# A decoder layer on eight cores: all integer-weight copies on ScalarE, projections by high parts with tile 1 in its own PSUM pair, and a new order

## The chip, the cores and the metric

The kernel runs on the 8 cores of one Trainium2 chip, as one program with different data. A core has TensorE (PE), VectorE (DVE), ScalarE (ACT), GpSimd (POOL) and SyncE (SP), which here only issues DMAs. The metric is the device time of the slowest core, in microseconds; the median of three runs of the kernel before is 209.36 us.

## What is computed

One decoder layer, three residual blocks, for 4 sequences of 512 tokens with 512 channels. Cut to what matters:

```
x = x + attn(layernorm(x))      # q,k,v = x@W + b; rotary; feature map sin/cos(R q/|q|);
                                # mixes the heads of one token; @Wo + bo
x = x + expert(layernorm(x))    # two int8 linears: scale by s, round to +-127,
                                # integer product, rescale; silu(gate)*up between them
x = x + ffn(layernorm(x))       # weights are lut[idx], 16 values; silu(gate)*up, down
```

Each core owns 256 of 512 tokens of one sequence for the last part, and half of the heads for all 512 tokens in the attention.

## The kernel before, in words

**Tiles and stages.** Tokens go in 4 tiles of 128 (2 own tiles at the end); channels in KD = 4 blocks of 128. Each float32 matrix product is three f16 products, high by high, high by low and low by high (`product`, L985). In order of time a core does:

- Start: x is loaded, normalized (`stats`, `shift`, `norm`), transposed on PE (`xT`, L1038) and split by ACT into a high part and by DVE into a low part (`xsplit`, L617, L781). The projection weights (4 loads of 512 KB, `w_load`, L439) are split likewise (`weights`, L610 and L761; the bias L606 and L771).
- Projections (`qkv`): for each tile, 4 steps of 6 products of 512 columns into two PSUM banks, fb 0 and 1, and two bias products (L1061). ACT then reads them out three times (`q_out` L630, `v_out` L636, `square` L623), and only then does the next tile start, in the same two banks.
- Attention, per tile: rotation on POOL and DVE (`turned` L533 and L796, `sum` L514), length (L786, and the power on POOL, L524), `rot` (L802, L807), `proj` on PE (L1071, L1072), `whole` (ACT, L642), `part` (DVE, L811), `sine` (L646), `score` (PE, L1083), `masked` (L820), `mix` (PE, L1094), `o_high` (L650), `o_low` (L824). The values go out to DRAM and back in another layout (`v_spill` L424, `v_fill` L432); `mix` waits for them. Then `wo` (L1105, then L985) and `x1` (L836).
- Quantization, twice (r = 0 and 1): peaks are transposed on PE, ratio and factors are computed, spread over partitions (`spread`, L1002), x and weights multiplied (L893, L900, and POOL L546), their row maxima taken (L910), steps and inverses (L917, L921), rounded on ACT (`round_x`, `round_w`, L663), transposed on PE (`x_T`, `w_T`, L1136), copied out of PSUM (`x_copy` on ACT, L670; `w_copy` of tiles 0 and 1 on DVE, L927, of tiles 2 and 3 on ACT, L676) and multiplied (`product`, L1154).
- The last block (`gate`, `up`, `down`, all L985).

**The filler.** Beside all this the 33 chunks of the last block's weights are made from their indices: an index load (`index`, L409), a compaction on ACT (`compact`, L583), a round through DRAM (`spill`: ACT L588 out, SP L417 back in four copies), four `features` per pair of chunks on DVE (L749), four `decode` steps of 8 matmuls per chunk on PE (L994), then the high part (ACT), the `remainder` on PE (L1028) and the low part (L601, L831). They may run at any time before their use, and fill PE beside the other work.

**What sets the order.** Each engine runs a list that is written out by hand: `MERGE` has a string per engine, one letter per step, and `STEPS` says which steps a letter stands for, in turn; `order(engine)` expands it. An engine does nothing out of that order, so a step that waits holds up all behind it, on SP too, where waits stand ahead of DMA issues. In the lists of before:

- SP loads x0, x1, then all projection weights and biases, then x2, x3, and the first two index loads between them; `v_spill.3` stands behind `spill.4` and `side.1`, `side2.3` behind `spill.8`.
- ACT's `v_out.3` stands behind `sine.2`.
- DVE does `stats.3` after `length.0`, and features 4.1 and 4.2 ahead of `o_low.3`.
- PE does decode 0.0 to 1.3 after `proj.0`, and 15.3 is the last decode step ahead of `product.0`; `x_T.0` stands between 13.3 and 14.1. Decode 27.3 is the last step ahead of the first gate product.

Semaphores tell an engine that its input is there; `qkv_ready` counts tiles, `wqT_done` and `wqT_done_act` count copied weight tiles on either engine.

Of the kernel before, what the change touches and what calls it, by code (L numbers as in the profile page):

```python
# [59 lines left out]
QUARTERS = P // R  # L60
FB_BANKS = 3
# [24 lines left out]
    "PE": (
        "ttIIIIIIItItIIIIQxxxxxxxxFIIIUIQxFWxxxxxxxFUQxFxxxxWUQxFxxxWUxFxxxWxxFxZZZZxxFxxxxFxxxxxxF6xxxFxFxx!xxxxFxxxF)"
        "xx)`xx`xFx)x``)|++x++xFxxxxFxx6xxxxFxxxxF!xxFxxxxxxx)xF``xx``x|+)Fxx+xxxxxxxxx=xx=xxxxxx~d~d~d~~'edded~'~dxxxx"
        "xxxxxxxxxxxxxxxx~e'd~ed~'de~d'e'e'e'eee'''"
# [45 lines left out]
def numbers(first, second=None):  # L135
# [20 lines left out]
    "I": ("qkv", numbers(TILES, KD)), "J": ("square", numbers(TILES)), "K": ("q_out", numbers(TILES)),  # L156
# [29 lines left out]
def decoder_kernel(nc, xperm, xnat, side, sideT, ctx_w, ctxT, wqkv, bqkv, wo, bo, rmat, lut, indices,  # L186
                   cosN, sinN, mask, ident, quarter, solve, flip, out):
    with ExitStack() as ctx:
# [90 lines left out]
        def quant_buffers(home):  # L279
# [27 lines left out]
        qk_psum = fbf[:, 0:NQK]  # L307
        v_psum = fbf[:, NQK:NQKV]
# [30 lines left out]
            sem("qkv_ready"), sem("sq_ready"), sem("q_ready"), sem("v_ready"), sem("sum_ready"), sem("n2_ready"), sem("rn_ready"))  # L339
# [18 lines left out]
        wqT_done_act = sem("wqT_done_act")  # L358
# [199 lines left out]
        def _(act):  # L558
# [13 lines left out]
            def step(kind, b, m):  # L572
# [45 lines left out]
                elif kind == "square":  # L618

                    act.wait_ge(qkv_ready, n)  # L620
                    if n > 1:
                        act.wait_ge(sum_ready, n - 1)
                    nc.scalar.activation(sq, qk_psum, ACT.Square).then_inc(sq_ready, 1)  # L623
                elif kind == "q_out":

                    act.wait_ge(qkv_ready, n)
# [3 lines left out]
                    nc.scalar.activation(q, qk_psum, ACT.Copy).then_inc(q_ready, 1)  # L630
# [345 lines left out]
        def _(pe):  # L976
# [31 lines left out]
            def step(kind, b, m):  # L1008
# [271 lines left out]
```

## Time and profile before

| what | value |
|---|---|
| median of 3 runs (lowest, highest) | 209.36 us (208.88, 210.06) |
| the profiled execution, its own time | 209.62 us |
| its span on the slowest core, core 0 | 207.8 us |
| spans of the other cores | 202.6 to 207.1 us |
| PE busy on core 0 | 178.9 us, 86% |
| DVE, ACT, POOL busy | 147.4, 103.0, 61.0 us |

The profile is one execution, read on core 0. A span runs from the first to the last instruction; the time of the execution is 1.8 us longer. A busy time is that of the union of an engine's instructions; a PE that issues slowly because it waits between two matmuls can still count as busy, as ends of matmuls are modelled. In rows of the timeline the first number is the start, the second how long the group took, then engine, line, operation, what is written and read, the count, and in brackets how long the engine had been idle and what ended that.

### The profile page before, as it was taken

Reading aid. Unit: us, or ns where it says so; the run is one execution under the profiler, and the core shown is the slowest. Engines: PE = TensorE matmul, PEld = TensorE weight load, DVE = VectorE, ACT = ScalarE, POOL = GpSimd, SP = SyncE. Lnnn points to the kernel's source line nnn. Section 1 sums busy time; section 2 is a strip of 40 time slices with the busy share of each in tenths; the row PEclk is TensorE's granted clock in tenths of the full one; section 3 lists DMA queues with packets and bytes.
Section 4 is the critical chain, followed back from the end, with each engine's and each line's share of the span. In section 5 each row is a group of like instructions: output and inputs, shape, how many; then the busy total and the mean of one; then the engine's idle time right before and its main releaser. Section 6 shows DMA issues by size and latency. Waiting matters only on the chain.

```text
span 207.8 us, 5466 instructions; the slowest of 8 cores (202.6 to 207.8 us)
## 1 busy us (share of the span) xinstructions
PE 178.9 (86%) x2278; PEld 97.0 (47%) x2280; DVE 147.4 (71%) x281; ACT 103.0 (50%) x176; POOL 61.0 (29%) x55
## 2 busy tenths in 40 slices
PE   0049697999998969989868999999999999999994
PEld 0034253445555534434423434444378776477741
DVE  2178379999999959989999789999926361703202
ACT  2193556654975622285758767686635121223200
POOL 4200499999970000220470001500202110402110
PEclk9999999999999999999995799999999999999999
DMA  5894189978676665998594321700520410000002
GB/s 158 246 310 141 22 178 295 285 230 262 150 210 166 140 234 192 279 290 302 102 282 174 113 92 58 271 6 0 188 95 28 125 40 3 3 0 0 3 0 101
DMA packets 20531, 30.00 MB, mean 144 GB/s; under 512 B 6615, under 2 KB 10840, under 8 KB 20506
## 3 DMA queue, kind: packets, MB, share of 16 engines
q1 hardware_dynamic: 18058, 27.52, 44.2%
q10 hardware_dynamic: 2448, 2.13, 3.1%
q8 instruction: 18, 0.29, 0.6%
q14 instruction: 7, 0.06, 0.1%
HBM read 26.46 MB, written 3.18 MB: 143 GB/s over the span
## 4 chain that ended last, share of the span: by engine, by line
PE 45%; DVE 28%; DMA 11%; ACT 7%; issue 5%; SPq 2%; DVEq 0%; ACTq 0%
PE fb L985 17%; PE cb L994 13%; DVE features L749 9%; PE qb L985 7%; DMA region<-wqkv 4%; DMA idx_raw<-indices 4%; DMA idx_rep<-idx_scr 4%; DVE small L910 2%; PE fb L994 2%; DVE home L937 1%; DVE region L811 1%; PE qb L1094 1%; PE qb L1083 1%; PE cb L1028 1%; ACT home L663 1%
## 5 line engine op out<-in xcount | busy, mean ns | idle before, releaser
L994 PE MATMUL cb<-features,table 128*32 128x512 fp8e5 (+1 forms) x864 | 55.2, 386 | 3.2 <-issue 1.6
L749 DVE TENSOR_SCALAR features<-idx_rep,flip_sb 128x2048 uint16<-128x2048 uint16 (+2 forms) x68 | 49.6, 763 | 4.9 <-PE cb L994 4.7
L994 PEld LDWEIGHTS cb<-features,table 128*32 128x32 f16 x864 | 21.5, 97 | 27.4 <-issue 8.6
L985 PE MATMUL fb<-wqkv_h,xnT 128*128 128x512 f16 x64 | 20.9, 394 | 3.6 <-ACT home L623 1.9
L583 ACT ACTIVATE idx_code<-idx_raw 128x1024 uint8<-128x1024 int32 (+2 forms) x17 | 17.2, 1019 | 8.2 <-DMA idx_raw<-indices 8.2
L964 DVE TENSOR_TENSOR sil<-sil,fb 128x256 f32<-128x256 f32 (+1 forms) x11 | 4.6, 420 | 22.5 <-PE fb L985 21.9
L551 POOL TENSOR_TENSOR home<-sil,home 128x256 f16<-128x256 f32 (+1 forms) x11 | 7.5, 686 | 43.2 <-ACT home L570 43.2
L524 POOL TENSOR_TENSOR rn<-rn,mhalf 128x24 f32<-128x24 f32 x4 | 17.6, 4394 | 0.1
L496 POOL TENSOR_TENSOR rstdq<-rstdq,mhalf 128x1 f32<-128x1 f32 x6 | 4.1, 690 | 39.7 <-DVE rstdq L712 39.7
L985 PE MATMUL qb<-down,home 128*128 128x512 f16 (+1 forms) x66 | 15.6, 379 | 0.0
L985 PE MATMUL fb<-xnT,gate_h 128*128 128x256 f16 (+1 forms) x88 | 15.0, 273 | 0.0
L985 PE MATMUL fb<-xnT,up_h 128*128 128x256 f16 (+1 forms) x88 | 15.0, 273 | 0.0
L1038 PE MATMUL qb<-id,xa 128*128 128x128 f32 x16 | 3.4, 352 | 12.9 <-ACT xa L564 12.9
L985 PE MATMUL fb<-wqkv_l,xnT 128*128 128x512 f16 x32 | 12.6, 395 | 0.0
L985 PEld LDWEIGHTS fb<-wqkv_h,xnT 128*128 128x128 f16 x64 | 6.4, 101 | 12.7 <-issue 3.9
L697 ACT ACTIVATE sil<-fb 128x256 f32<-128x256 f32 (+1 forms) x11 | 4.2, 382 | 16.3 <-PE fb L985 15.7
L994 PE MATMUL fb<-features,table 128*32 128x512 fp8e5 x192 | 12.1, 380 | 0.0
L985 PE MATMUL fb<-xnT,up_l 128*128 128x256 f16 (+1 forms) x44 | 12.0, 273 | 0.0
L985 PE MATMUL fb<-xnT,gate_l 128*128 128x256 f16 (+1 forms) x44 | 12.0, 273 | 0.0
L538 POOL TENSOR_TENSOR small<-small,phalf 128x4 f32<-128x4 f32 x2 | 3.5, 1752 | 28.0 <-DVE small L880 28.0
L533 POOL TENSOR_TENSOR region<-region,sin_sb 128x384 f32<-128x384 f32 x8 | 10.5, 1333 | 2.6 <-ACT region L630 2.4
L570 ACT ACTIVATE home<-sil 128x256 f16<-128x256 f32 (+1 forms) x11 | 4.4, 413 | 12.0 <-DVE sil L964 12.0
(157 smaller groups left out, 343.7 us busy)
## 6 DMA issues: line engine op xcount, KB each, us to landing
idx_raw<-indices SPq DMA_DIRECT2D x31, 256.0 KB, 5.5
idx_rep<-idx_scr SPq DMA_DIRECT2D x15, 512.0 KB, 5.3
region<-wqkv SPq DMA_DIRECT2D x4, 512.0 KB, 9.0
idx_scr<-idx_code ACTq DMA_DIRECT2D x15, 128.0 KB, 3.2
xa<-xperm SPq DMA_DIRECT2D x4, 256.0 KB, 6.6
home<-wo SPq DMA_DIRECT2D x4, 256.0 KB, 5.4
xa<-xnat SPq DMA_DIRECT2D x4, 256.0 KB, 4.4
home<-sideT SPq DMA_DIRECT2D x4, 256.0 KB, 5.9
```

The source lines that it names most:

```text
L496: nc.gpsimd.tensor_tensor(rstd2[a][:, t:t + 1], rstd2[a][:, t:t + 1], mhalf[:, 0:1], ALU.pow).then_inc(rstd_ready[a], 1)
L524: nc.gpsimd.tensor_tensor(rn[:, m % 2], rn[:, m % 2], mhalf[:], ALU.pow).then_inc(rn_ready, 1)
L533: last = nc.gpsimd.tensor_tensor(half(qsin, a), half(q, 1 - a), half_row(sin_sb, m, a), ALU.mult)
L551: nc.gpsimd.tensor_tensor(hT[0:M, 1, m, :], sil[0:M, m % 2, :], hT[0:M, 0, m, :], ALU.subtract).then_inc(h_lo, 1)
L570: nc.scalar.activation(hT[0:M, 0, u, :], sil[0:M, u % 2, :], ACT.Copy).then_inc(h_hi, 1)
L583: nc.scalar.activation(idx_code[:, b % CODES, 0:columns], idx_raw[:, b % RAW, 0:columns], ACT.Copy, scale=float(1 << CODE_SHIFT)).then_inc ...
L697: nc.scalar.activation(sil[0:M, m % 2, :], ffn_bank(2 * m)[0:M, 0:OWN], ACT.Silu, scale=1.0 / WSCALE).then_inc(silu_ready, 1)
L749: V.tensor_scalar(features[:, g % RING, 0:words], idx_rep[:, b % REPS, 0:words], flip_sb[:, m:m + 1], None, ALU.bitwise_xor).then_inc(feat ...
L910: V.tensor_reduce(small[:, 16 + 4 * i + t:17 + 4 * i + t], quant[b].operands[r][i][:, t, :], AX.X, ALU.max, apply_absolute_value=True).the ...
L964: V.tensor_tensor(sil[0:M, m % 2, :], sil[0:M, m % 2, :], ffn_bank(2 * m + 1)[0:M, 0:OWN], ALU.mult).then_inc(h_ready, 1)
L985: last = T.matmul(dst, a, b, start=start and n == 1, stop=stop and n == total)
L994: last = T.matmul(decoded(k)[R * q:R * q + R, 0:columns], table[:, part, m, :], slot[:, pair * q + columns * i:pair * q + columns * i + co ...
```

## The change

Four things. All eight `w_copy` steps run on ACT (as the last four tiles' do before), with one semaphore `wqT_done` for all. The projections of tile 1 go to banks fb 2 and 3 (`PROJ_BANK`), and each tile has its own `qkv_ready`. Within a `qkv` step the two products of high parts come first, behind waits for high parts only; the waits for low parts stand between the products. And all five lists are new. `proj.0` now waits for the readout of tile 1, as it writes where tile 1's projections were.

```diff
+PROJ_BANK = (0, 2, 0, 0)
...
-        "aabgcgbbbchahAaAciAliAcAjACAhjlAAjCAAmCAACAAmlkjCmnnlkAmnCnpkAAAAAkCooAAACAoCoAApACCCCACACAAACCCfff"
+        "AaacAagbgbbbaAhchhiAcAciClAjAAlACmnjmCAAnlACjljAAmmCCnnkkkAkAAAAACAooAAAACAAoAoCCppACACAAACCCACCfff"
...
-    "I": ("qkv", numbers(TILES, KD)),
+    "I": ("qkv", [(t, k) for t in (0, 2, 3) for k in range(KD)]), "§": ("qkv", [(1, k) for k in range(KD)]),
...
-                elif kind == "w_copy" and m % TILES >= TILES // 2:
+                elif kind == "w_copy":
...
-                        "p (k s) -> p k s", k=kd), ACT.Copy, scale=-1.0, bias=-OFFSET_HALF).then_inc(wqT_done_act, 1)
+                        "p (k s) -> p k s", k=kd), ACT.Copy, scale=-1.0, bias=-OFFSET_HALF).then_inc(wqT_done, 1)
...
-                elif kind == "w_copy" and m % TILES < TILES // 2:
-                    r, t = m // TILES, m % TILES
-                    kd = (KD, KI)[r]
-                    dve.wait_ge(wqT_ready, n)
-                    V.tensor_scalar(quant[b].intsT[r][1][:, :, P * t:P * t + P], qb[:, t % 2, 0:P * kd].rearrange(
-                        "p (k s) -> p k s", k=kd), -1.0, OFFSET_HALF, ALU.mult, ALU.subtract).then_inc(wqT_done, 1)
...
-                    if k == 0 and t:
-                        pe.wait_ge(q_ready, t)
-                        pe.wait_ge(sq_ready, t)
-                        pe.wait_ge(v_ready, t)
-                    if k == 0:
-                        pe.wait_ge(xT_lo, t + 1)
-                    if t == 0:
-                        pe.wait_ge(weights_lo, k + 1)
+                    if k == 0 and t >= 2:
+                        before = 1 if t == 2 else t
+                        pe.wait_ge(q_ready, before)
+                        pe.wait_ge(sq_ready, before)
+                        pe.wait_ge(v_ready, before)
...
-                    for c, col in enumerate(columns):
-                        product(fb[:, c, :], [(xnT[:, 0, k, tok], xnT[:, 1, k, tok], wqkv_h[:, k, col], wqkv_l[:, k, col])],
-                                start=k == 0, stop=False)
+                    if k == 0:
+                        pe.wait_ge(xT_hi, t + 1)
+                    if t < 2:
+                        pe.wait_ge(weights_hi, k + 1)
+                    for part, (x, w) in enumerate(((xnT[:, 0], wqkv_h), (xnT[:, 0], wqkv_l), (xnT[:, 1], wqkv_h))):
+                        if part == 1 and t < 2:
+                            pe.wait_ge(weights_lo, k + 1)
+                        if part == 2 and k == 0:
+                            pe.wait_ge(xT_lo, t + 1)
+                        for c, col in enumerate(columns):
+                            T.matmul(fb[:, PROJ_BANK[t] + c, :], x[:, k, tok], w[:, k, col],
+                                     start=k == 0 and part == 0, stop=False)
...
                     if n == 1:
                         pe.wait_ge(setup_v, 2)
+                        pe.wait_ge(q_ready, 2)
+                        pe.wait_ge(sq_ready, 2)
+                        pe.wait_ge(v_ready, 2)
```

The new lists, as far as the text below speaks of them, with the steps written out:

- SP begins: index 0, x0, x1, identity, index 1, x2, biases and the four weight loads, x3, index 2, constants. Later: `v_spill.3`, `out_load.3`, index 12 and 13, `v_fill.2`, `v_fill.3`, `spill.4`, `spill.5`, `side.2`, `side.3`, `xnat.0` to `xnat.2`. `side2.3` stands ahead of `spill.8`.
- ACT begins: `norm.0`, `compact.0`, `spill.0`, `norm.1`, `xsplit.0`, `weights.0`, `norm.2`, `xsplit.1`, `weights.1`, `bias`, `weights.2`, `weights.3`, `q_out.0`, `v_out.0`, `square.0`. `v_out.3` comes after `sine.1` and ahead of `whole.2`. In the first quantization it does `round_w.0`, `round_x.0`, `round_x.1` first, and all copies.
- DVE does `stats.0`, `.1`, `.2` and, ahead of `turned.0`, `stats.3`; `o_low.3` ahead of features 4.1 and 4.2; `peak_w.1` after features 10.0; features 8.1 to 8.3 ahead of `inv_w.3`; and no `w_copy`.
- POOL does `sum.0` ahead of `length.0`, and so for tiles 1 and 2.
- PE does `qkv` 0.0, 1.0, 1.1, 0.1, 0.2, 0.3, `xT.2`, 1.2, 1.3, then tile 2, then decode 0.0 to 1.3 around `xT.3`, then `proj.0`. `x_T.0` stands behind decode 14.3; 17.2 is the last decode step ahead of `product.0`, and 28.1 the last ahead of the first `up` product.

## Rows read from the trace of the kernel before

**Rows 1.** Spans and granted clock of the cores

```profile
core 0: 207.8 us, clock 0.984
core 1: 203.1 us, clock 1.000
```

**Rows 2.** Stage, core 0: PE, PEld, DVE, ACT, POOL busy; PEclk, DMA share, GB/s

```profile
45.00:65.00 20.00, 19.05 (x444) 10.45 (x446) 19.90 (x24) 12.50 (x19) 15.71 (x7) 1.00 0.75 218
```

**Rows 3.** Timeline of all engines, start to tile 1's projections

```profile
9.65 1.06 ACT L610 ACTIVATE wqkv_h<-region 128x1024 f16<-128x1024 f32 x1 [7.63 <-DMA region<-wqkv]
...
12.81 1.75 DVE L771 SCALAR_TENSOR_TENSOR bias_h<-region,bias_h 1x1536 f16<-1x1536 f32 x1 [0.78 <-ACT bias_h L606]
...
15.20 3.49 DVE L761 SCALAR_TENSOR_TENSOR wqkv_l<-region,wqkv_h 128x1024 f16<-128x1024 f32 x3
...
22.39 0.81 ACT L630 ACTIVATE region<-fb 128x768 f32<-128x768 f32 x1 [5.10 <-PE fb L1061]
...
24.28 0.38 PE L985 MATMUL fb<-wqkv_h,xnT 128*128 128x512 f16 x1 [1.93 <-ACT home L623]
...
25.29 0.69 DVE L753 BATCH_NORM_STATS2 statsa<-xa 128x6 f32<-128x512 f32 x1
...
32.37 0.39 PE L985 MATMUL fb<-wqkv_h,xnT 128*128 128x512 f16 x1 [1.44 <-ACT region L630]
```

**Rows 4.** Stretches of the start, columns as in rows 2

```profile
8.00:9.00 1.00, 0.00 (x0) 0.00 (x0) 0.00 (x0) 0.00 (x0) 0.00 (x0) 1.00 0.81 301
...
5.00:6.00 1.00, 0.00 (x0) 0.00 (x0) 0.93 (x4) 0.00 (x0) 0.55 (x1) 1.00 0.50 127
```

**Rows 5.** Timeline of DVE, end of the attention

```profile
73.63 1.41 DVE L749 TENSOR_SCALAR features<-idx_rep,flip_sb 128x2048 uint16<-128x2048 uint16 x2
77.26 0.69 DVE L824 TENSOR_TENSOR region<-qb,region 128x512 f16<-128x512 f32 x1 [2.23 <-ACT region L650]
```

**Rows 6.** Timeline of PE, end of the attention

```profile
75.47 1.09 PE L1094 MATMUL qb<-region 32*32 32x64 f32 x64
...
78.12 0.39 PE L1105 MATMUL fb<-bias_h,ones 128*128 128x512 f16 x1
```

**Rows 7.** Timeline of SP, the last values and side loads

```profile
68.92 0.33 SPq L432 DMA_DIRECT2D region<-vscr  x1
...
70.77 0.58 SPq L470 DMA_DIRECT2D home<-sideT  x1
```

**Rows 8.** Timeline of PE, first quantization, core 0

```profile
108.83 0.40 PE L1136 MATMUL fb<-minus_id,home 128*128 128x128 f16 x4 [1.80 <-ACT home L663]
...
119.52 1.67 PE L1154 MATMUL fb<-region 128*128 128x512 bf16 x7
```

**Rows 9.** The same on core 1

```profile
106.36 0.40 PE L1136 MATMUL fb<-minus_id,home 128*128 128x128 f16 x4 [1.80 <-ACT home L663]
...
114.57 1.89 PE L1154 MATMUL fb<-region 128*128 128x512 bf16 x8
```

**Rows 10.** Core 0 in the first quantization, columns as in rows 2

```profile
112.00:114.00 2.00, 2.00 (x19) 0.52 (x18) 2.00 (x11) 1.18 (x3) 0.00 (x0) 0.50 0.10 34
```

**Rows 11.** Timeline of ACT, first quantization: rounds and weight copies

```profile
108.05 0.72 ACT L663 ACTIVATE home<-home,small 128x512 f32<-128x512 f32 x1 [1.47 <-DVE small L921]
...
118.08 1.08 ACT L676 ACTIVATE region<-qb 128x512 bf16<-128x512 f32 x2 [0.28 <-PE qb L1136]
```

**Rows 12.** Timeline of POOL: the last weight tile of the first quantization

```profile
107.17 1.26 POOL L546 TENSOR_TENSOR home<-home 128x512 f32<-128x512 f32 x1 [0.52 <-DMA home<-side]
```

**Rows 13.** Timeline of DVE: maxima, then the last split ahead of the gate

```profile
105.44 1.26 DVE L910 TENSOR_REDUCE small<-home 128x1 f32<-128x512 f32 x2
...
150.55 1.28 DVE L958 TENSOR_TENSOR xnT<-qb,xnT 128x512 f16<-128x512 f32 x2
```

**Rows 14.** Timeline of PE, the last block

```profile
152.63 0.39 PE L985 MATMUL fb<-xnT,gate_h 128*128 128x256 f16 x2
...
175.40 3.63 PE L994 MATMUL cb<-features,table 128*32 128x512 fp8e5 x64
```

More of the change, by code:

```diff
@@ L155 @@
     "w": ("bias", numbers(1)), "y": ("turns", numbers(1)), "z": ("out_weights", numbers(KD)),
-    "I": ("qkv", numbers(TILES, KD)), "J": ("square", numbers(TILES)), "K": ("q_out", numbers(TILES)),
+    "I": ("qkv", [(t, k) for t in (0, 2, 3) for k in range(KD)]), "§": ("qkv", [(1, k) for k in range(KD)]), "J": ("square", numbers(TILES)), "K": ("q_out", numbers(TILES)),
     "L": ("v_out", numbers(TILES)), "M": ("length", numbers(TILES)), "N": ("turned", numbers(TILES)),
@@ L306, in decoder_kernel @@
         fbf = fb[:].rearrange("p b n -> p (b n)")
-        qk_psum = fbf[:, 0:NQK]
-        v_psum = fbf[:, NQK:NQKV]
+        qk_psum = [fbf[:, PROJ_BANK[t] * 512:PROJ_BANK[t] * 512 + NQK] for t in range(TILES)]
+        v_psum = [fbf[:, PROJ_BANK[t] * 512 + NQK:PROJ_BANK[t] * 512 + NQKV] for t in range(TILES)]
         turn_psum = fbf[:, 1024:1024 + NQK]
@@ L338, in decoder_kernel @@
         qkv_ready, sq_ready, q_ready, v_ready, sum_ready, n2_ready, rn_ready = (
-            sem("qkv_ready"), sem("sq_ready"), sem("q_ready"), sem("v_ready"), sem("sum_ready"), sem("n2_ready"), sem("rn_ready"))
+            [sem(f"qkv_ready_{t}") for t in range(TILES)], sem("sq_ready"), sem("q_ready"), sem("v_ready"), sem("sum_ready"), sem("n2_ready"), sem("rn_ready"))
         qn_ready, qT_ready, qcos_ready, qsin_ready, rot_ready = (
@@ L618, in step @@
                 elif kind == "square":
-                    act.wait_ge(qkv_ready, n)
+                    act.wait_ge(qkv_ready[m], 1)
                     if n > 1:
                         act.wait_ge(sum_ready, n - 1)
-                    nc.scalar.activation(sq, qk_psum, ACT.Square).then_inc(sq_ready, 1)
+                    nc.scalar.activation(sq, qk_psum[m], ACT.Square).then_inc(sq_ready, 1)
                 elif kind == "q_out":
-                    act.wait_ge(qkv_ready, n)
+                    act.wait_ge(qkv_ready[m], 1)
                     if n > 1:
@@ L629, in step @@
                         act.wait_ge(qsin_ready, n - 1)
-                    nc.scalar.activation(q, qk_psum, ACT.Copy).then_inc(q_ready, 1)
+                    nc.scalar.activation(q, qk_psum[m], ACT.Copy).then_inc(q_ready, 1)
                 elif kind == "v_out":
-                    act.wait_ge(qkv_ready, n)
+                    act.wait_ge(qkv_ready[m], 1)
                     if n > 1:
                         act.wait_ge(v_out, 64 * (n - 1))
-                    nc.scalar.activation(vtok, v_psum, ACT.Copy, scale=1.0 / WSCALE).then_inc(v_ready, 1)
+                    nc.scalar.activation(vtok, v_psum[m], ACT.Copy, scale=1.0 / WSCALE).then_inc(v_ready, 1)
                 elif kind == "whole":
@@ L1060, in step @@
                         for c, col in enumerate(columns):
-                            last = T.matmul(fb[:, c, :], ones2[:], bias_h[:, col], start=False, stop=True)
-                        last.then_inc(qkv_ready, 1)
+                            last = T.matmul(fb[:, PROJ_BANK[t] + c, :], ones2[:], bias_h[:, col], start=False, stop=True)
+                        last.then_inc(qkv_ready[t], 1)
                 elif kind == "proj":
@@ L1129, in step @@
                         else:
-                            pe.wait_ge(wqT_done, TILES // 2 * r + t - 1)
+                            pe.wait_ge(wqT_done, n - 2)
                     if i == 0 and t >= FB_BANKS:
```

28 lines of the change are left out of this document (13 added, 15 removed).

## The prediction

> **What bounds the kernel now.** I read the spans of the cores first, then stretches, then the timeline of each engine around the places that the diff moves. The spans [rows 1] run from 202.6 to 207.8 us, and the slowest core counts. On core 0 the first `product` of the quantization starts at 119.52 [rows 8] and its span ends 88.3 us later; on core 1 it starts at 114.57 [rows 9] and the span ends 88.5 us later [rows 1]. So the second part takes the same everywhere, and the cores differ by when they get to `product.0`.
>
> Ahead of that point two things bound. In 45 to 65 us DVE is busy 19.90 of 20 us and PE 19.05 [rows 2]: PE has decode work to fill with, and DVE, whose list is in order, sets when the attention goes on. At the start PE waits for weights, and twice for ACT's readout of the projections: 1.93 us ahead of tile 1 and 1.44 us ahead of tile 2 [rows 3]. In the quantization PE waits for ACT's rounds (1.80 us ahead of `x_T.0`, [rows 8, 9]), and on core 0 the granted clock stands at 0.50 after that [rows 10].
>
> **The change part by part.** The sum is made for core 0 against its own 209.62 us (span 207.8 us and 1.8 us around it); the median of the runs is 0.26 us lower, about a thousandth.
>
> *1. The start.* Two index loads and x2 are put ahead of the projection weights, 768 KB. At the 301 GB/s of a good stretch that is 2.6 us, at the 127 GB/s of a poor one 6.2 us [rows 4]; I take 2.6 us. Then ACT's `weights.0`, which started at 9.65 as its load landed [rows 3], starts at 12.2. It, `norm.2`, `xsplit.1`, `weights.1` and the bias are five operations on ACT, 4.5 us if they average a little under the 1.06 us of the first, and end at about 16.7. DVE's bias step (1.75 us) and two low parts (3.49 us for three, 1.16 us each, [rows 3]) end at 16.7 + 1.75 + 2.3 = 20.8; six products and the bias later, tile 0 is ready at about 22.2. Before, `q_out.0` started at 22.39 [rows 3]. So high parts first lets PE work while low parts are made, and the later loads eat it: 0 us. Ends: 2.6 us earlier, if the weights land as before; 3.6 us later, if they come at the poor rate.
>
> *2. The second bank pair.* Tile 1 no longer waits for the readout of tile 0, nor tile 2 for that of tile 1: PE gains 1.93 + 1.44 us [rows 3], and about 2 us more, as half of tile 1 is done before tile 0 is. By the end of tile 2 PE is some 5 to 6 us ahead. Alone I count this at 0: DVE is the engine that is late next [rows 2], and PE's lead is given back waiting for `rot`, `masked` and `o_low`. It is the cover for part 3, though: DVE's gain can pass only because PE's work is done earlier.
>
> *3. DVE and the values.* From `turned.0` to `o_low.3` DVE's list loses `stats.3` (0.69 us, [rows 3]; now in a gap before) and features 4.1 and 4.2 (1.41 us, [rows 5]; they move to where PE does `wo`, whose 52 products cover them). And it loses a stall: `o_low.3` waited 2.23 us [rows 5], since `mix.3` started only at 75.47 [rows 6], its values having been fetched by a DMA issued at 68.92 [rows 7], behind `v_out.3` after `sine.2`. Now `v_out.3` comes a tile earlier and `v_fill.3` follows. `wo.0` (78.12, [rows 6]) comes 0.7 + 1.4 + 2.2 = 4.3 us earlier. Ends: 0, if SP is late (below), and 6, if PE's lead and DVE's fewer waits add up. From `wo` to `spread` the lists hold the same work: 0.
>
> *4. The first quantization.* ACT gets two more copies, 0.54 us each [rows 11], at the end of its chain: +1.1. The round begins later by a maximum (two in 1.26 us, [rows 13]): +0.6, for `round_w.0` is first. The side load for POOL's last tile is ahead of `spill.8` and no longer waited for: -0.5 [rows 12]. Features 8.1 to 8.3 (2 us) stand ahead of the last inverse; I cost them at nothing, because ACT then still has rounds queued at up to 0.72 us each [rows 11]; if ACT is not behind, they cost up to 2. The DVE copies removed come after the last inverse and free nothing on this chain. Sum +1.2; ends -1 and +3.2.
>
> *5. After `product.0`.* Seven decode steps more (16.0 to 17.2) are done by then, 0.45 us each (64 matmuls, eight steps, in 3.63 us, [rows 14]). That would be 3.1 us less for PE behind it. But the other chain is hardly shorter: the last split ahead of the gate ended at 150.55 + 1.28 = 151.83 [rows 13], 0.8 us before the gate began at 152.63 [rows 14]. So 0.8 us, and two steps of chunk 28 moved ahead of the gate, 0.9 us: -1.7. Ends -3 and +1 (the two ACT copies of the second quantization on that chain). In the last block only the order changes, and PE is full: 0.
>
> Sum: 0 + 0 - 4.3 + 1.2 - 1.7 = -4.8; 209.62 - 4.8 = 204.8, and with the median's offset **204.6 us**.
>
> **The rivals.**
>
> *The clock (ends slower).* Between `x_T.0` and `product.0` core 0 took 10.7 us with its clock at 0.50 for most of it [rows 8, 10], core 1 8.2 us at full clock [rows 9]. Now decode 14.1 to 14.3 run ahead of `x_T.0` and the round is later, so PE sits idle longer there than the 1.8 us of before, and then eleven decode steps lie between `x_T.0` and `product.0`: 5.0 us, with seven more transposes at up to 0.40 us [rows 8] 7.8 us. At half clock they take 15.6 and hold up the transposes that ACT waits for: up to +7.8, 212.4 us. It turns the sign when the half clock lasts for more than 11.6 us (half of it, 5.8, is what lies between 204.6 and 210.4); for less it gives 206 to 210. Against it: no stretch of that length in this trace, and core 1 idled as long [rows 9] and kept its clock of 1.000 [rows 1].
> In the Trainium skill ("TensorE: Matmul & The Clock Gate", Part 1) an idle PE is put on half clock, and activity frees it. The drop of core 0 after its idle time agrees; by that rule the order of the change asks for such a drop on every core.
>
> *Late weights.* If loads are strictly taken in their order and at the poor rate, tile 0 is ready at about 25.8 and all behind it 3.6 us later: 208.2 us. For: 5 to 6 us [rows 4] lies just where the weights would move. Against: the other stretch.
> The Trainium skill ("DMA: Bandwidth & Descriptors", Queues, rings and completion order) says that each DMA engine takes a queue's descriptors in ring order; by it the three loads put ahead cost their full time, which is the term I took.
>
> *SP holds the side loads (no change).* `v_spill.3` and `v_fill.3` wait for the attention, and `spill.5` for ACT, with `side.2`, `side.3` and the second x loads behind them on SP. If these come as late as `side.3` was before (issued 70.77, [rows 7]), DVE stands at `peak_w.0`, ahead of `x1.0`, and the 4.3 us are lost: 208.9 us. Against: `spill.5` needs `high.4`, which has no reason to be later.
>
> *The clock stays.* If the slowest core keeps its clock, it gains the 10.7 - 8.2 = 2.5 us besides, and with an early start up to 2.6: 199.5 to 202.1 us.
>
> **How the numbers follow.** Forecast (202.5 to 206.5) 0.42; clock stays 0.15; late weights 0.13; SP 0.13; the clock 0.17, of which 0.10 end above 210.4. About 0.5%, 1.05 us, is what a measurement of this kernel can tell from no change, so faster is below 208.3 and slower above 210.4. Faster: 0.42 + 0.15, two thirds of late weights and a third of the clock's, 0.71. Slower: 0.10 of the clock and 0.04 for SP and weights together, 0.14. Same: 0.15. The range leaves out the better end of the fourth rival and most of the clock's: 199.5 to 210.
>
> **What would show it.** `q_out.0` at 21 to 24 us and no wait between the projections of tiles 0, 1 and 2 (parts 1, 2); `o_low.3` without a wait, and `wo.0` at 73 to 75 on core 0 (part 3); `product.0` 17 to 19 us after `spread` (part 4); about 86.7 us from it to the end (part 5). Wrong: `wo.0` at 77 or later, DVE waiting at `peak_w.0`, a granted clock of 0.50 for over 10 us, or over 88 us behind `product.0`.

## The result, and the profile after

The changed kernel takes 1.0078 times the time of the kernel before (95% interval 1.0047 to 1.0109): 0.8% slower, where 2.3% faster was forecast. On the median of before that is 211.0 us, above the stated range of 199.5 to 210. In the profiled runs of e1, e3 and e4 below, some cores ran at a granted clock of 0.87 to 0.88 throughout; their means leave those cores out, and e1 and e4 have no ratio, as too few of their runs were free of this.

The spans of the changed kernel, to be held against [rows 1]: the slowest core is now 209.7 us, and no core is below 203.0.

```profile
core 0: 206.7 us, clock 0.991
core 1: 203.0 us, clock 0.997
...
core 6: 209.7 us, clock 0.992
core 7: 203.9 us, clock 0.991
```

One core says little here, as the cores differ by several us. So I took the start of ten steps from the timeline of every core (of `rot.3` its second operation) and averaged over the eight cores of each profiled run (over 4 cores for e1, over 6 for e3 and e4):

```
start, us      weights.0 q_out.0 rot.3 score.3 mix.3 wo.0 spread product.0 silu.0 last y
before            8.2     21.3   63.4   69.3   73.4  76.1  100.2   116.1   150.9  201.8
after            12.2     24.1   64.6   71.3   76.3  79.8  102.9   119.5   154.5  203.4
e1 loads early   12.3     24.5   65.4   72.1   77.8  81.8  104.9   121.5   156.5  205.4
e2 code shift    12.2     24.0   64.5   70.2   75.7  82.2  106.4   122.9   157.9  206.8
e3 tile 0 first  12.2     22.7   63.5   70.3   75.2  78.9  101.9   118.4   153.5  202.3
e4 + weights      9.0     21.8   62.2   68.1   73.2  77.0  100.0   116.6   151.6  200.4
e5 loads held    12.3     24.3   65.1   73.3   75.9  78.6  101.6   118.1   153.1  202.0
e6 = e4 + e5      9.0     21.8   62.5   71.8   74.2  76.9   99.9   116.4   151.5  200.3
e7 context late   8.0     21.1   63.1   69.1   73.6  76.6   99.9   115.6   150.9  201.9
e8 copies alone   8.4     21.6   63.6   69.5   73.7  76.4  100.3   117.6   153.4  204.3
e9                8.9     21.6   63.3   70.9   73.4  76.0   99.0   115.6   150.6  199.5
e10               9.0     21.7   63.5   71.1   75.2  78.2  101.2   117.7   152.7  201.6
e11 copies back   9.0     21.8   63.5   71.0   73.6  76.2   99.2   120.3   159.6  208.5
e12 bank alone    8.5     21.2   63.7   70.0   74.2  76.8  100.5   116.7   151.4  202.4
```

The line "after" minus the line "before" tells where the time went: +2.8 us at `q_out.0`, of which 1.6 are made up by `rot.3`; then three losses of 0.8 to 0.9 us each, up to `score.3`, `mix.3` and `wo.0`; 1.0 gained up to `spread`; 0.7 and 0.2 lost up to `product.0` and `silu.0`; 2.0 gained behind it. 3.7 us are lost ahead of `wo.0`, where 4.3 were to be won.

**The start.** The timeline of the changed kernel on core 6, to be read beside [rows 3]:

```profile
12.21 1.04 ACT L610 ACTIVATE wqkv_h<-region 128x1024 f16<-128x1024 f32 x1
...
15.39 1.91 PE L1054 MATMUL fb<-wqkv_h,xnT 128*128 128x512 f16 x4
...
18.57 2.36 DVE L761 SCALAR_TENSOR_TENSOR wqkv_l<-region,wqkv_h 128x1024 f16<-128x1024 f32 x2
...
21.09 1.03 PE L1054 MATMUL fb<-wqkv_h,xnT 128*128 128x512 f16 x4
...
24.11 0.59 PE L1061 MATMUL fb<-bias_h,ones 128*128 128x512 f16 x2
...
24.74 0.81 ACT L630 ACTIVATE region<-fb 128x768 f32<-128x768 f32 x1 [6.09 <-PE fb L1061]
```

The first weights are split at 12.2 us, as forecast, and the last low part is done at 18.57 + 2.36 = 20.9. But tile 0's bias products run at 24.1: PE was busy all the time from 15.4, with 12 products of tile 1 ahead of steps 0.1 to 0.3 of tile 0, and four of the first took 1.91 us, later 1.03.

**The end of the attention.** PE on core 0, to be read beside [rows 6]; the number in brackets is idle time and what ended it, and "issue" means that nothing which the profile shows did:

```profile
71.49 1.04 PE L988 MATMUL cb<-features,table 128*32 128x512 fp8e5 x13
75.95 0.40 PE L988 MATMUL cb<-features,table 128*32 128x512 fp8e5 x3 [3.43 <-issue]
76.28 1.58 PE L1097 MATMUL qb<-region 32*32 32x64 f32 x64
77.79 1.90 PE L988 MATMUL cb<-features,table 128*32 128x512 fp8e5 x16
...
80.55 0.39 PE L1108 MATMUL fb<-bias_h,ones 128*128 128x512 f16 x1
```

In the middle of `decode.7.0`, three products ahead of `mix.3`, PE stands still for 3.43 us, though a step only waits at its start. All eight cores show this stop at the same product, 1.6 to 4.0 us long. On cores 3 and 6 a second one splits the 64 products of `mix.2`; core 6:

```profile
69.87 0.74 PE L1097 MATMUL qb<-region 32*32 32x64 f32 x34
73.24 0.73 PE L1097 MATMUL qb<-region 32*32 32x64 f32 x30 [2.63 <-issue]
```

A stop can cost twice: with it or behind it the granted clock falls on five of the eight cores (0, 2, 4, 6 and 7), part of the time to the lower of its two levels (1.2 of 2.4 GHz). The stretches of core 0, columns as in [rows 2], show 0.79 and then 0.64, over three us each, `mix.3` takes 1.58 us instead of 1.09, and 16 decode products 1.90 instead of 1.05:

```profile
72.00:75.00 3.00, 0.53 (x9) 0.04 (x2) 1.58 (x3) 0.60 (x1) 0.00 (x0) 1.00 1.03 339
75.00:78.00 3.00, 2.04 (x71) 1.58 (x74) 0.00 (x0) 0.09 (x1) 0.00 (x0) 0.79 0.98 260
78.00:81.00 3.00, 3.00 (x31) 1.00 (x24) 2.46 (x4) 1.31 (x3) 0.00 (x0) 0.64 1.00 298
```

The Trainium skill ("TensorE: Matmul & The Clock Gate", Part 1) has it that an idle PE is put on half clock; this trace agrees on those five cores, while cores 1, 3 and 5 stood for 1.7, 2.0 and 2.5 us in `decode.7.0` and stayed at 1.00.

**What the stop is.** The page of the changed kernel lists the DMA queues (packets, MB, share):

```profile
q1 hardware_dynamic: 18058, 27.52, 43.0%
q10 hardware_dynamic: 2448, 2.13, 3.0%
q8 instruction: 18, 0.29, 0.6%
```

Queue q8 moves 18 packets of 16 KB in the run. I counted PE's records in the trace, 4681 on core 0. On every core the stop in `decode.7.0` lies ahead of record 1723, and on cores 3 and 6 the one in `mix.2` ahead of record 1467: 256 apart. So PE's program comes in blocks of 256 instructions, 16 KB, and the trace has the time of each packet. In the last third of the changed kernel, where DMA is nearly idle, a packet starts between 1.3 us ahead of PE's entry into the block before and 1.8 us behind it, takes 0.9 to 1.5 us, and PE is never held up. For the block at record 1723 PE entered the block before at 67 to 73 us, the packet started 3.3 to 5.5 us later (mean 4.2), took 1 us, and PE went on 1.3 to 1.6 us after its end. Before the change the packet started after 0.9 to 3.0 us (mean 1.7). Counted from the last record ahead of the border to the first behind it, some 0.4 us more than the idle time in brackets, the stop is 2.0 to 4.4 us (mean 2.9), and was 0.4 to 2.0 (mean 1.0) before; the stops given for e1, e5, e7, e9 and e10 are counted so.

What differs is the backlog, the bytes that a core's engines have issued and that are not yet moved when PE enters the block before: 0.4 MB on average before (0.1 to 0.8 on the eight cores), 1.6 MB after (1.4 to 2.1). Over four such blocks (the one of the stop and the three ahead of it), the fourteen kernels profiled here and eight cores (448 packets) backlog and delay have a correlation of 0.79. The backlog's source is SP. Its queue in the changed kernel on core 0, to be read beside [rows 7]:

```profile
59.47 4.08 SPq L432 DMA_DIRECT2D region<-vscr  x2
63.65 2.13 SPq L417 DMA_DIRECT2D idx_rep<-idx_scr  x2
65.83 1.05 SPq L470 DMA_DIRECT2D home<-sideT  x2
66.92 2.68 SPq L463 DMA_DIRECT2D xa<-xnat  x3
69.67 0.72 SPq L409 DMA_DIRECT2D idx_raw<-indices  x1
70.44 0.64 SPq L463 DMA_DIRECT2D xa<-xnat  x1
71.13 2.62 SPq L409 DMA_DIRECT2D idx_raw<-indices  x4
```

SP stands in `v_fill.3` until `mix.1` is done, and then sends 3.8 MB in ten us (2 x 512 and 11 x 256 KB), into the stretch where PE runs through its densest blocks: `mix` and `score`, 128 instructions each in little over 1 us. Before, `spill.4` had gone at 58 to 60 us, and `context.0` stopped SP until `o_low.3`, with five index loads behind it. The Trainium skill ("Runtime: NRT & Kernel Launch", Instruction fetch mechanics) says that programs come in blocks of 16 KiB or 256 instructions by a DMA queue of the sequencer's own, and calls crossing a border mostly hidden. The count agrees; here this crossing was not hidden, it cost 2.0 to 4.4 us, and the measurement decides.

The stop was there before as well: PE on core 0 of the kernel before, rows that I had not read.

```profile
71.94 1.58 PE L994 MATMUL cb<-features,table 128*32 128x512 fp8e5 x22
75.15 0.39 PE L994 MATMUL cb<-features,table 128*32 128x512 fp8e5 x2 [1.63 <-issue]
```

The values of `mix.3` were close behind it: of the four loads of values on that core the slowest took 6.1 us, and that is the one issued at 68.92, so they landed at 75.0.

```profile
DMA to landing us min/median/max: 4.7/5.4/6.1
```

On seven of the eight cores they landed 0.3 to 0.6 us ahead of `mix.3` (1.9 us on core 1), and PE came to it from decode products without a wait. After the change they landed 7 to 12 us ahead of it.

**Behind `product.0`.** Two rows of stretches from `silu.0` to the last sum on core 1, columns as above, before and after:

```profile
149.41:200.37 50.96, 50.58 (x478) 35.22 (x476) 17.84 (x34) 13.12 (x31) 7.50 (x11) 1.00 0.08 26
```

```profile
151.35:200.22 48.87, 48.49 (x450) 33.54 (x448) 16.48 (x31) 11.97 (x29) 7.89 (x11) 1.00 0.07 22
```

PE is full in both, and has 28 products less after: 16 of the two decode steps moved ahead of the gate, 12 of `up.0`, which now stands ahead of `gate.0`. Those 12 only change sides of `silu.0`. Counted to the first product of the last block instead, `product.0` is followed by it after 32.3 us instead of 33.3 on this core, and from there to the last sum it takes 51.7 instead of 52.5.

### The profile page after: what moved, and what is told of

The parts are those of the page before. It is cut to its first block, busy times and chain, and to the rows that moved or that the text cites. A ratio compares the mean times of both kernels' runs of the same rounds, so it can differ in the third digit from the quotient of the medians.

```text
span 209.7 us, 5470 instructions; the slowest of 8 cores (203.0 to 209.7 us)
## 1 busy us (share of the span) xinstructions
PE 182.1 (87%) x2280; PEld 96.6 (46%) x2280; DVE 143.8 (69%) x277; ACT 105.2 (50%) x180; POOL 64.8 (31%) x55
## 4 chain that ended last, share of the span: by engine, by line
PE 41%; issue 23%; DVE 16%; POOL 12%; DMA 3%; ACT 2%; SPq 1%; DVEq 0%; POOLq 0%; ACTq 0%
PE fb L979 14%; PE cb L988 8%; PE qb L979 7%; PE fb L1054 5%; DVE features L749 4%; POOL region L533 4%; DMA xa<-xperm 3%; POOL rn L524 2%; POOL home L514 2%; POOL small L538 2%; PE fb L988 2%; PE qb L1097 2%; POOL home L546 2%; PE fb L1075 1%; DVE xa L836 1%
## 5 line engine op out<-in xcount | busy, mean ns | idle before, releaser
L988 PE MATMUL cb<-features,table 128*32 128x512 fp8e5 (+1 forms) x864 | 56.1, 381 | 4.7 <-issue 1.8
L749 DVE TENSOR_SCALAR features<-idx_rep,flip_sb 128x2048 uint16<-128x2048 uint16 (+2 forms) x68 | 48.2, 741 | 5.2 <-PE cb L988 5.2
L1054 PE MATMUL fb<-wqkv_h,xnT 128*128 128x512 f16 x64 | 19.1, 412 | 1.6 <-ACT region L636 1.2
L496 POOL TENSOR_TENSOR rstdq<-rstdq,mhalf 128x1 f32<-128x1 f32 x6 | 5.1, 849 | 42.3 <-DVE rstdq L712 42.3
L583 ACT ACTIVATE idx_code<-idx_raw 128x1024 uint8<-128x1024 int32 (+2 forms) x17 | 17.2, 1013 | 1.6 <-DMA idx_scr<-idx_code 1.2
L524 POOL TENSOR_TENSOR rn<-rn,mhalf 128x24 f32<-128x24 f32 x4 | 17.6, 4406 | 0.0
L979 PE MATMUL qb<-down,home 128*128 128x512 f16 (+1 forms) x66 | 15.7, 379 | 0.0
L533 POOL TENSOR_TENSOR region<-region,sin_sb 128x384 f32<-128x384 f32 x8 | 12.6, 1592 | 3.1 <-ACT region L630 3.1
L1054 PE MATMUL fb<-wqkv_l,xnT 128*128 128x512 f16 x32 | 10.4, 410 | 0.2 <-DVE wqkv_l L761 0.2
```

The lines of the kernel that those rows point to most:

```text
L496: nc.gpsimd.tensor_tensor(rstd2[a][:, t:t + 1], rstd2[a][:, t:t + 1], mhalf[:, 0:1], ALU.pow).then_inc(rstd_ready[a], 1)
L524: nc.gpsimd.tensor_tensor(rn[:, m % 2], rn[:, m % 2], mhalf[:], ALU.pow).then_inc(rn_ready, 1)
L533: last = nc.gpsimd.tensor_tensor(half(qsin, a), half(q, 1 - a), half_row(sin_sb, m, a), ALU.mult)
L583: nc.scalar.activation(idx_code[:, b % CODES, 0:columns], idx_raw[:, b % RAW, 0:columns], ACT.Copy, scale=float(1 << CODE_SHIFT)).then_inc ...
L749: V.tensor_scalar(features[:, g % RING, 0:words], idx_rep[:, b % REPS, 0:words], flip_sb[:, m:m + 1], None, ALU.bitwise_xor).then_inc(feat ...
L979: last = T.matmul(dst, a, b, start=start and n == 1, stop=stop and n == total)
```

## The experiments

Twelve kernels. Their ratios are against the kernel before; an edit is shown against the changed kernel, in e7, e8 and e12 against the kernel before, in e11 against e9. Edits are given in names of steps on an engine's list; "mean" is that of the table above.

### e1: six loads earlier

```diff
 SP: ... v_spill.2 index.11
+    side.2 xnat.0 xnat.1
     spill.3 out_load.2
+    side.3 xnat.2 xnat.3
     v_spill.3 out_load.3 index.12 index.13 v_fill.2 v_fill.3 spill.4 spill.5
-    side.2 side.3 xnat.0 xnat.1 xnat.2
     index.14
-    xnat.3
     index.15 ...
```

> The changed kernel, with six loads on SyncE's queue (two side loads, four second x loads, 256 KB each) issued at 46 to 55 us instead of 66 to 72. Theory 'code': in the changed kernel TensorE stands three products ahead of mix.3 on all eight cores, 1.6 to 4.0 us, because the block of its instructions that begins there is loaded behind a DMA backlog (all 16 DMA engines busy from 68 to 84 us). With 1.5 MB less in the backlog this stop falls to under 1.5 us on most cores, wo.0 (mean of the cores 79.8) comes 1.5 to 2.5 us earlier and the time falls by 1 to 2.5 us. Theory 'values': mix.3 waits for its values (v_fill.3), which these loads don't precede: the stop keeps its length and wo.0 stays within 0.7 us.

The stop did not shrink: 1.5 to 5.4 us on the eight cores. SP sent five index loads from 67.6 us on (core 2) in place of the loads moved away, so the backlog at the block's call was still 1.6 MB. The edit missed what it was to change. That the stop kept its length is what 'values' expected, but `wo.0` came 2.0 us later, so it fits neither theory well.

### e2: 128 waits ahead of PE's program

```diff
+            for _ in range(128):
+                pe.wait_ge(setup_p, 1)
             for kind, b, m in order("PE"):
```

> The changed kernel, with 128 satisfied semaphore waits put at the start of TensorE's program, where it is idle anyway: half a block of 256 instructions, so all later block borders fall 128 instructions earlier in the program; loads and order are as they were. Theory 'code': no stop three products ahead of mix.3 on any core; a stop without a releaser appears instead inside score.3 (some 14 of its 64 products in) or at the last products of mix.3, 1 to 4 us long, as the DMA backlog is the same. Time within 2 us either way. Theory 'values' or any wait on data: the stop stays where it is, three products ahead of mix.3, 1.6 to 4.0 us.

Core 0, timeline of PE:

```profile
73.28 0.52 PE L1086 MATMUL qb<-region 32*32 32x64 f32 x18 [2.44 <-issue]
...
81.88 0.45 PE L1108 MATMUL fb<-bias_h,ones 128*128 128x512 f16 x1 [4.45 <-issue]
```

On all eight cores the stop ahead of `mix.3` is gone; one stands in `score.3` with 18 products left (1.5 to 4.2 us), another ahead of `wo.0` (1.7 to 4.7). The first was expected after some 14 of the 64 products and comes after 46: the trace has 64 records of waits more, not 128, so the borders moved by a quarter of a block. By count they are where they were: the stops lie ahead of records 1723 and 1979, 256 apart. Ratio 1.0181 (1.0131 to 1.0231), and the last sum 3.4 us later in the mean than in the changed kernel, more than the 2 us expected. The stops follow the position in the program and no datum.

### e3: tile 0 first, and e4: weights first as well

```diff
 PE:  xT.0 xT.1 qkv.0.0
+     qkv.0.1 qkv.0.2 qkv.0.3
      qkv.1.0 qkv.1.1
-     qkv.0.1 qkv.0.2 qkv.0.3
      xT.2 qkv.1.2 ...
```

and for e4 also

```diff
-SP:  index.0 x0 x1 id index.1 x2 bias w0 bias w1 w2 w3 x3
+SP:  x0 x1 id w0 bias bias w1 w2 w3 index.0 x2 index.1 x3
-ACT: norm.0 compact.0 spill.0 norm.1 xsplit.0 weights.0 norm.2 xsplit.1 weights.1 ...
+ACT: norm.0 norm.1 xsplit.0 weights.0 xsplit.1 weights.1 bias weights.2 weights.3 norm.2 compact.0 ...
 DVE: (stats.2 and shift.2 behind weights.3)
```

> The changed kernel, with TensorE's projection steps of tile 0 all ahead of those of tile 1 (before: two of tile 1's four steps lay between them). Theory 'tile 1 in front': the late start (q_out.0 at 23.0 to 24.8 us, 2.8 later than before) is partly the 12 products of tile 1: q_out.0 comes 1.5 to 2.5 us earlier, at about 21.8 to 22.3, 1.2 us after the last low part of the weights (20.8 to 20.9). Rival, as the prediction had it: the low parts on VectorE set tile 0's end, and q_out.0 moves by less than 0.5. For the time: if the attention is bound by its chain from q_out.0, 0.5 to 2 us less; if the late code block decides, less than 0.5 us.

> As e3_tile0_first, and in addition the projection weights are loaded ahead of the first index loads and of x tile 2, as in the kernel before, with ScalarE's and VectorE's first steps in the order that this needs. Theory 'late weights': weights.0 on ScalarE starts at 9 to 10 us instead of 11.6 to 13.2, and q_out.0 comes 2 to 3 us earlier than in e3_tile0_first, at 19 to 20.5; if the attention is bound by its chain, the time falls by 1 to 3 us against e3. Rival: index data come later (compact.0 and spill.0 stand behind the weights), TensorE runs out of decode work ahead of proj.0 and the gain is lost: time within 0.5 us of e3. If the late code block decides, its stop ahead of mix.3 grows by what the start gained.

e3: `q_out.0` 1.4 us earlier, at 22.7, just under the bound given; the 12 products of tile 1 did it, not the low parts. `wo.0` and the last sum come 0.9 and 1.1 us earlier in the mean. The ratio, 1.0145 (1.0069 to 1.0222), rests on two runs and does not show it; all cores kept idle stops of 2.2 to 3.3 us ahead of `mix.3`. e4: `weights.0` 3.2 us earlier, but `q_out.0` only another 0.9, less than expected (the splits of weights and bias on ACT and DVE and PE's slow first products still lie between); the last sum 1.9 us earlier than in e3. Both parts of the late start are real, and the attention passes them on: together they are worth 2.3 us at `q_out.0`, 2.8 at `wo.0` and 3.0 at the last sum.

### e5: loads held back, and e6: with the start of e4

```diff
 SP: (side and xnat loads as in e1)
     v_spill.3 out_load.3 index.12 index.13
+    spill.4 index.14 index.15
     v_fill.2 v_fill.3
-    spill.4
     spill.5
+    context.0
     index.16 ... spill.9
-    context.0
     context.1 ...
```

> The changed kernel with SyncE's queue as in e1 (side and second x loads at 46 to 55 us), and more: spill.4 and index.14, index.15 ahead of v_fill.2, and context.0, which waits for o_low.3, right behind spill.5, so that index.16 to index.19 are held back until the attention is done, as the kernel before did it. In e1 the five index loads went out at 67 to 71 us in place of the loads moved away, so the backlog was no smaller. Theory 'code block behind the backlog': between v_fill.3 and o_low.3 only spill.5 (512 KB) is issued; the block of TensorE's program that begins three products ahead of mix.3 starts to load at most 3 us after it is asked for (in the changed kernel 3.3 to 5.5, in e1 2.6 to 6.6, before 0.9 to 3.0), the stop is 0.3 to 2 us instead of 2.0 to 4.4, and wo.0 comes at 77 to 79 (mean of the changed kernel 79.8). Rival: the loads of index 16 to 19 come too late and VectorE or ScalarE wait for them behind wo: then spread minus wo.0 grows over 23.0 and the time does not fall.

> e5 and e4 together: weights loaded first, tile 0 projected first, loads held back until o_low.3. If start and code block are separate costs, both gains add: wo.0 at 73 to 75.5 (mean of e4 76.5 or so), and the slowest core 203 to 206, 1.5 to 3 per cent less than the kernel before. Rival: the attention is bound by VectorE's list or by index data, and an earlier start only makes it wait: within 1 us of e5.

e5: the packet now starts after 0.6 to 2.8 us (mean 1.2), the stop is 0 to 1.6, `mix.3` follows `score.3` by 2.6 us instead of 5.0, and the ratio is 1.0002 (0.9959 to 1.0045). `spread` minus `wo.0` stays at 23.0. But `score.3` is 2 us later, as `mix.2` now waits for its values. In e6, core 5:

```profile
69.27 1.93 PE L1097 MATMUL qb<-region 32*32 32x64 f32 x64 [4.09 <-DMA region<-vscr]
```

e6: ratio 0.9865 (0.9808 to 0.9921), less than the 1.5 to 3 per cent expected. It is 1.7 us ahead of e5 at `wo.0`, but the two gains do not add there: `wo.0` at 76.9 and the last sum at 200.3 are those of e4 (77.0 and 200.4), which has the start alone. The short stop is paid for ahead of it, `score.3` at 71.8 instead of e4's 68.1. Whether the slowest core gains over e4 is not shown, as e4 has no ratio.

### e7: `context` late in the kernel before

```diff
 SP:  ... side.3
-     context.0
      xnat.2 index.16 ... spill.9
+     context.0 context.1
 DVE: (peak_w.1 behind features.9.1)
```

> The kernel before with one thing of the new order alone: context.0 and context.1 behind spill.9 on SyncE's queue (and peak_w.1 on VectorE moved behind features.9.1, as it waits for context.0). SyncE then no longer stops for o_low.3, and index.16 to index.20 go out while scores and mixes run. Theory 'code block behind the backlog': the stop three products ahead of mix.3 (0.35 to 2.0 us in the kernel before) grows by 1 to 3 us on most cores and wo.0 (75.6 mean) comes 1 to 2 us later; of that the earlier index loads and peak_w.1 out of the way may give back 1 us by spread. Rival: the stop depends on something else in the new order; it stays at 0.35 to 2.0.

The stop stayed: 0.1 to 2.6 us, mean 1.1 (before 0.4 to 2.0, mean 1.0), the packet's delay 0.9 to 2.7. The expectation was wrong: in that order the index loads go out only from 73 us on, after the block has been asked for (68 to 69 us). The ratio is 0.9920 (0.9881 to 0.9959), yet the mean of the spans is 204.6 us as before. One gain that was expected is there: from `wo.0` to `spread` it takes 23.3 us instead of 24.1 in the mean, and 24.4 instead of 26.7 on the worst core. From `product.0` to `silu.0` it takes 35.3 instead of 34.8. Whether the first of these makes the ratio, through the slowest core, is not shown.

### e8: the copies alone

```diff
-                elif kind == "w_copy" and m % TILES >= TILES // 2:
+                elif kind == "w_copy":
...
-                elif kind == "w_copy" and m % TILES < TILES // 2:
...
```

> The kernel before with one part of the change alone: all copies of transposed weight integers on ScalarE, its order otherwise kept. As the prediction costed it: two copies of 0.54 us more at the end of the first chain, so product.0 comes about 1.1 us later after spread (before 15.1 to 17.6), and the time rises by 0.5 to 1.2 us. Rival: ScalarE has room between its rounds, or VectorE's copies were the later ones: within 0.5 us.

Ratio 1.0075 (1.0028 to 1.0123). `product.0` comes 17.3 us after `spread` instead of 15.9, and `silu.0` 35.8 after it instead of 34.8: the copies cost 1.4 us in the first quantization and 1.0 in the second. In the first, the clock has a part: it fell there on seven of the eight cores, and on five before. Between cores that kept it, 16.3 us stand against 15.2, so the copies themselves cost 1.1 to 1.2. ACT on core 2, to be read beside the two copies of [rows 11], and PE's wait for them (total, times, longest):

```profile
114.50 2.24 ACT L675 ACTIVATE region<-qb 128x512 bf16<-128x512 f32 x4
```

```profile
PE qb L1129 <- ACT region L675: 1.8, 2, 1.1
```

### e9: loads spread and held, e10: spread and not held

```diff
 SP (e9): ... v_spill.2 index.11
+    side.2 side.3 xnat.0 xnat.1 xnat.2 xnat.3
     spill.3 out_load.2
+    index.12 index.13 v_fill.2 v_spill.3 out_load.3 spill.4 index.14 index.15 v_fill.3 spill.5 context.0
     index.16 ...
 (start as in e4; e10 is e9 with context.0 behind spill.9)
```

> e6 with SyncE's queue mended once more. In e5 and e6 mix.2 waited 2.4 to 4.1 us for its values, as v_fill.2 stood behind spill.4 and index.14, index.15, and ScalarE waited for index.12. Here the side loads and all second x loads go out behind index.11 (at 44 to 50 us), then spill.3, out_load.2, index.12, index.13, v_fill.2, v_spill.3, out_load.3, spill.4, index.14, index.15, v_fill.3, spill.5, context.0. Theory 'two costs of the queue, values and code': mix.2 waits under 1 us for its values, the stop ahead of mix.3 stays under 2 us, score.3 comes 6 to 7 us after rot.3 (e6: 6.7 to 11.6), wo.0 at 73 to 75.5 and the time 1 to 2 us under e6's. Rival: the loads moved to 44 to 50 us delay the replicated indices or an earlier code block (the one ahead of proj.2) by as much, and the time is e6's within 0.7 us.

> e9 with context.0 left where the change puts it, behind spill.9: SyncE doesn't stop for o_low.3, and index.16 to index.18 go out right behind spill.5. Theory 'code block behind the backlog': the stop ahead of mix.3 is 1 to 3 us longer than in e9 on most cores (2 to 4 us), wo.0 1 to 2 us later. Rival, after e7, where the stop did not grow: the loads of index 16 to 18 come after the block has been asked for, and stop and time are e9's within 0.7 us.

The two differ in the place of one step. Against e4, which has the start alone, e9 is 0.9 us earlier at `wo.0` and e10 1.2 later, so at `wo.0` 2.8 of the 3.8 us that e9 gains over the changed kernel are the start. e9: 0.9833 (0.9779 to 0.9886), 206.67 us in the median, the fastest of all here and 2.4% under the changed kernel by the two ratios. e10: 1.0032 (0.9997 to 1.0068). Held, the packet starts after 0.6 to 2.4 us and the stop is 0 to 1.2 (mean 0.4); not held, 2.6 to 4.5 and 1.5 to 3.2 (mean 2.1), and `wo.0` comes 2.2 us later. The stretches show it, core 6 of e9 and core 2 of e10:

```profile
69.00:72.00 3.00, 3.00 (x94) 1.50 (x92) 1.89 (x3) 2.20 (x4) 0.00 (x0) 1.00 0.52 183
72.00:75.00 3.00, 3.00 (x145) 2.20 (x144) 2.86 (x5) 1.52 (x3) 0.00 (x0) 1.00 0.00 0
```

```profile
72.00:75.00 3.00, 2.37 (x85) 1.26 (x78) 2.86 (x6) 1.83 (x4) 0.00 (x0) 1.00 0.97 321
75.00:78.00 3.00, 0.78 (x15) 0.35 (x18) 0.43 (x1) 0.00 (x0) 0.00 (x0) 0.79 0.66 234
```

The backlog now sits elsewhere. In e9 the block ahead of `proj.2` stops PE for 1.6 to 3.8 us (mean 2.4, before 0.5), as on core 6, which eats part of the gain:

```profile
57.35 1.22 PE L1075 MATMUL fb<-region,rc_sb 128*128 128x512 f32 x1 [3.20 <-issue]
```

### e11: copies back on DVE, in e9

```diff
 DVE: ... inv_w.3 features.9.0
+     w_copy.0
      features.9.1 features.9.2
+     w_copy.1
      ... features.13.0
+     w_copy.4
      features.13.1
+     w_copy.5
 (code and semaphores of the copies as in the kernel before)
```

> e9 with one part of the change undone: the first half of the copies of transposed weight integers back on VectorE (behind features.9.0 and 9.2, and features.13.0 and 13.1), the rest of the order as the change has it. In the kernel before the copies alone on ScalarE cost 1.3 us between spread and product.0 and 1.0 us behind it. If ScalarE's chain is the bound here too: product.0 comes 0.7 to 1.5 us sooner after spread (16.4 to 16.7 in the changed kernel) and the time falls by 1 to 2 us. Rival: the new order has made room for them on ScalarE, and VectorE, which comes to its copies late, now is waited for: product.0 as late or later, time within 0.5 us or above.

Ratio 1.0266 (1.0193 to 1.0339). `product.0` comes 21.1 us after `spread`: PE waits for DVE's copies (core 3):

```profile
PE qb L1146 <- DVE region L928: 5.7, 3, 3.3
```

The rival is right for this place: the new order sends `w_T.1` and `w_T.2` early, and DVE, behind its inverses, comes late. Another place on DVE was not tried, so whether ACT is the better engine for them stays open.

### e12: the bank pair alone

The projection code of the change in the kernel before, all lists as they were.

> The kernel before with one part of the change alone: tile 1's projection in the second PSUM bank pair, products of high parts first, no wait for a readout ahead of tiles 1 and 2 but that of tile 0; all orders as before. By the prediction: TensorE does not wait between the projections of tiles 0 and 1 (1.9 us before) and is about 2 to 3 us ahead at the end of tile 2, q_out.0 0 to 1 us earlier as products of high parts no longer wait for low parts; from there VectorE decides, and the time stays within 0.5 us. Rival: TensorE's lead reaches score and mix, wo.0 comes 1 to 2 us earlier and the time falls by 0.5 to 1.5 us.

Ratio 1.0044 (0.9999 to 1.0088): no gain, perhaps a small loss. From `weights.0` to `q_out.0` it took 12.7 us instead of 13.2, and PE did get ahead, only to wait for features, as on core 1:

```profile
37.51 0.61 PE L995 MATMUL cb<-features,table 128*32 128x512 fp8e5 x8 [1.09 <-DVE features L750]
38.95 1.28 PE L995 MATMUL cb<-features,table 128*32 128x512 fp8e5 x16 [0.83 <-DVE features L750]
```

## Why the prediction was wrong

Against the forecast, part 1 is off by 2.8 us and part 3 by more; parts 2 and 5 held.

- **Part 1, the start (0; +2.8).** The loads put ahead cost 4.0 us at `weights.0` in the mean, not 2.6; on core 0 it was 2.3, as that core was late before, so there the term held. What failed on every core is the overlap: "tile 0 is ready at about 22.2" followed the low parts only, and PE's own list has half of tile 1 ahead of tile 0's end (e3: 1.4 us).
- **Part 2, the bank pair (0 alone).** Right: the two waits are gone, PE comes to the bias products of tile 2 at 33.1 us instead of 37.6 on core 0, and alone the lead is given back (e12).
- **Part 3, DVE and the values (-4.3; +3.7 at `wo.0`, of which 2.8 stand at `q_out.0` already).** The largest miss: with the start repaired (e4) `wo.0` still comes 0.9 us later than before. From `q_out.0` to `rot.3` it takes 40.5 us instead of 42.1, which fits DVE's shorter list; the bank pair alone does not give it (e12: 42.5). The step that failed is the wait. The "stall" of 2.2 us at `o_low.3` was put down to the values of `mix.3`; 1.63 of it on core 0 were the late code block. The values did come much earlier, as forecast, and would have been the next bound within half a us. But the new SP order made that very block later: `o_low.3` waits 2.7 to 6.1 us, and `wo.0` on core 0 comes at 80.6, past the 77 that the prediction named as a sign of being wrong. From `rot.3` to `wo.0` it takes 2.5 us more, and the stop is 1.9 us longer. e2 shows that the stop follows the program's position, e9 against e10 that the loads behind `context.0` decide its length. With the start and this stop repaired (e9), `wo.0` comes at 76.0, as before: no run shows the 4.3 us there.
- **Spread (0; -1.0).** From `wo.0` to `spread` it takes 23.0 to 23.3 us on the eight cores, and took 23.1 to 26.7. Before, index loads stood behind `context.0`: on core 6 one that set out at 79.1 took 8.9 us, and PE waited 2.3 us for what ACT did behind that load. e7, which moves `context.0` away, brings 24.1 down to 23.3.
- **Part 4, the first quantization (+1.2; +0.7).** The mean hides two things. `product.0` comes 16.5 to 16.7 us after `spread` on all cores after the change; before, it came after 15.2 on the three cores that kept their clock there (1, 4 and 7) and after 15.7 to 17.6 on the five that did not. So at the full clock the term is 1.3 or a little more, close to the forecast, and on core 0, for which it was made, the stretch is 1.2 us shorter. That the new order keeps the clock is not tested by itself.
- **Part 5 (-1.7; -1.8).** On core 1 it is 1.1 ahead of the last block, where 0.8 was forecast, and 0.8 in it, where 0.9 was, though the second quantization's copies (1.0 alone) were counted only as a bound.
- **The rivals.** "The clock" did not come: no core lost it in the first quantization. What "the clock stays" asks for did, and the gain was lost ahead of it. Late weights came partly: 4.0 us in the mean lies between the 2.6 and the 6.2 of the two rates. "SP holds the side loads" had the right place and the wrong victim: SP did stop in `v_fill.3`, but what suffered was PE's program, not `peak_w.0`. No case had PE's own instructions as a transfer.

Open: in which way a code block is held up by loads ahead of it (e1's longest delay, 6.6 us, came with 1.5 MB in the backlog, its shortest, 2.6 us, with 1.3), the ratio of e7, why the clock falls behind some stops and not behind others of the same length, and the copies' best engine.

## What to carry to other kernels

Look for idle time marked "issue" in the middle of a step, at the same instruction on every core: here it was the program being loaded, and loads put just ahead of a dense stretch of short matmuls cost the stop and, on five of eight cores, the clock after it. A step that holds a DMA queue back can be worth keeping: in the order of e9, moving one wait (`context.0`) was 2% of the whole kernel. In the order of the kernel before the same move lengthened no stop (e7), so it is the backlog at that moment that has to be looked at. And when an engine's list interleaves two tiles, cost its own work up to the first tile's end, not only the inputs' arrival.

## What the hardware showed

As far as these traces show, a block of PE's program (256 instructions) is asked for at about the time when PE enters the block before it; with 1.6 MB of loads outstanding the packet started 4.2 us later, with 0.4 MB 1.7. On core 0 a stop of 3.4 us was followed by a granted clock of 0.79 and then 0.64 over three us each; on core 5 a stop of 2.5 us left it at 1.00.
